# Two attention loops of a fused transformer kernel: a later point for the FFN and AV matmuls, and key blocks in plain order

### What does this kernel compute?

```python
x = x + attn_a(layernorm(x), w_q, w_k, w_v, w_o)   # causal, width 1024
x = x + ffn(layernorm(x), Win, bin_, W1, b1, W2, b2, Wout, bout)
x = x + attn_b(layernorm(x), Wq, Wk, Wv, Wo, gamma, beta)  # causal, 16 heads
x = x + ffn(layernorm(x), Win, bin_, W1, b1, W2, b2, Wout, bout)
# attention: softmax(mask(q k^T / sqrt(d))) v, with the mask lower-triangular
# ffn: s = x Win + bin_; h = relu(s*W1 + b1); g = sum(h*W2) + b2; out = g Wout + bout
```

### What does the change do?

In `phase_1b` the hook is issued after the scores of block 2 instead of block 1, and the AV matmuls follow the scores by three blocks instead of two. In `phase_2b` the key blocks of chunks 1 to 3 are taken in plain order, so that the four masked ones come last (chunk 0 has only masked blocks, and chunks 4 to 7 had this order).

```diff
-                if kc == 1 and post_kc0 is not None:
+                if kc == 2 and post_kc0 is not None:
                     post_kc0()
-                if kc >= 2:
-                    emit_avs(kc - 2)
-            if kcnt >= 2:
-                emit_avs(kcnt - 2)
-            emit_avs(kcnt - 1)
+                if kc >= 3:
+                    emit_avs(kc - 3)
+            for k_ in range(max(0, kcnt - 3), kcnt):
+                emit_avs(k_)
...
-                if npiece == 1:
-                    order = list(range(max(0, kcnt - 4), kcnt)) + \
-                            list(range(0, max(0, kcnt - 4)))
-                else:
-                    order = list(range(kcnt))
+                order = list(range(kcnt))
```

### What does the profiler show before the change?

How to read it: one execution, slowest core, us unless ns; L and a number is a source line. 1 busy time by engine, 2 the same in 40 slices (tenths; PEclk the granted TensorE clock), 3 DMA queues, 4 the chain that set the end, 5 groups by cost and what they waited for, 6 DMA issues and landing times.

```text
span 5255.9 us, 45857 instructions; the slowest of 8 cores (5228.1 to 5255.9 us)
## 1 busy us (share of the span) xinstructions
PE 3385.6 (64%) x14380; PEld 1275.1 (24%) x14380; DVE 1695.4 (32%) x3093; ACT 1944.2 (37%) x2677; POOL 555.6 (11%) x916
## 2 busy tenths in 40 slices
PE   1157777567788656777555556666676677677762
PEld 1022322344455322222111111111121122121210
DVE  3222121443322334433134443343323222222226
ACT  0012223222222222223334343545556647556750
POOL 1100000000000001001222121211111111001110
PEclk9978888778888777888566666767777777787875
DMA  8733333211101043433100101000010110110000
GB/s 204 192 104 123 125 112 114 75 61 45 55 31 33 33 141 122 136 121 114 56 20 25 41 27 42 34 23 29 33 37 22 34 45 16 39 40 26 33 24 22
DMA packets 219359, 343.27 MB, mean 65 GB/s; under 512 B 88755, under 2 KB 119475, under 8 KB 219126
## 3 DMA queue, kind: packets, MB, share of 16 engines
q1 hardware_dynamic: 140198, 242.80, 14.1%
q0 software_dynamic: 25552, 80.76, 4.5%
q10 hardware_dynamic: 53376, 16.78, 1.3%
HBM read 260.60 MB, written 75.50 MB: 64 GB/s over the span
## 4 chain that ended last, share of the span: by engine, by line
PE 40%; DVE 19%; ACT 18%; issue 10%; DMA 9%; POOL 3%; DVEq 1%; SPq 0%; ACTq 0%; POOLq 0%
ACT arena_b L1272 9%; PE psQ L684 8%; PE pc L724 5%; PE pc L1238 4%; ACT k_sb L1272 4%; PE psQ L1068 4%; POOL arena_b L1281 3%; PE psQ L1265 2%; PE psQ L1317 2%; PE pc L1058 2%; DVE stat L811 2%; PE psQ L1322 2%; DVE arena_b L808 2%; DVE k_sb L808 1%; DVE stat L569 1%
## 5 line engine op out<-in xcount | busy, mean ns | idle before, releaser
L1272 ACT ACTIVATE arena_b<-psQ,negC 128x1024 bf16<-128x1024 f32 x792 | 864.4, 1151 | 497.0 <-PE psQ L1265 446.3
L684 PE MATMUL psQ<-arena_b 128*128 128x512 bf16 x2048 | 572.0, 433 | 148.7 <-ACT arena_b L700 49.7
L1238 PE MATMUL pc<-arena_b,v_sb 128*65 128x512 bf16 x1584 | 560.3, 440 | 119.0 <-POOL arena_b L1281 112.2
L1265 PE MATMUL psQ<-arena_b 64*128 64x512 bf16 x1528 | 349.6, 448 | 297.6 <-ACT arena_b L1272 199.3
L1328 DVE COPY arena_f<-psQ 64x512 f32<-64x512 f32 x64 | 43.7, 682 | 1396.1 <-PE psQ L1317 1396.1
L1272 ACT ACTIVATE k_sb<-psQ,negC 128x1024 bf16<-128x1024 f32 x360 | 416.4, 1157 | 27.6 <-PE psQ L1265 27.4
L1281 POOL TENSOR_SCALAR_AFFINE_SELECT arena_b<-arena_b 128x512 bf16<-128x512 bf16 x368 | 246.3, 697 | 1074.8 <-ACT arena_b L1272 1071.3
L1068 PE MATMUL psQ<-arena_b,k_sb 128*128 128x256 bf16 x2176 | 317.6, 296 | 29.2 <-ACT arena_b L1073 20.3
L724 PE MATMUL pc<-arena_b 128*128 128x512 bf16 x1024 | 254.5, 415 | 99.9 <-DMA arena_b<-wvB_s 52.6
L684 PEld LDWEIGHTS psQ<-arena_b 128*128 128x128 bf16 x2048 | 202.7, 107 | 466.7 <-issue 325.2
L691 ACT ACTIVATE arena_b<-psQ 128x512 bf16<-128x512 f32 x256 | 152.7, 596 | 429.3 <-PE psQ L684 203.6
(11 more groups left out here) (173 smaller groups left out, 4103.1 us busy)
## 6 DMA issues: line engine op xcount, KB each, us to landing
arena_f<-x SPq DMA_DIRECT2D x64, 512.0 KB, 7.1
arena_f<-xs SPq DMA_DIRECT2D x64, 512.0 KB, 4.9
arena_b<-wkT_s SPq DMA_DIRECT2D x16, 1024.0 KB, 7.7
arena_b<-wqT_s SPq DMA_DIRECT2D x16, 1024.0 KB, 6.9
arena_b<-wvT_s SPq DMA_DIRECT2D x16, 1024.0 KB, 6.9
xs<-arena_f POOLq DMA_DIRECT2D x32, 512.0 KB, 3.7
arena_b<-wkB_s SPq DMA_DIRECT2D x16, 1024.0 KB, 7.7
arena_b<-wqB_s SPq DMA_DIRECT2D x16, 1024.0 KB, 7.7
```

Source lines behind the costliest of these rows:

```text
L684: p.op("tensor", lambda e_, b=bank, ws=wslot, dc=dc, ec=ec: e_.matmul(b.ap()[:, :], wbuf[:, ws, dc % 4, ec * 128:(ec + 1) * 128], lnxT[:, ...
L1238: p.op("tensor", lambda e_, hh=hh, kc=kc, h=h, att=att, pos=pos, kcnt=kcnt: e_.matmul(pb[4 + hh].ap()[0:65, :], v_sbB[:, kc, h, :], att, s ...
L1265: p.op("tensor", lambda e_, b=bank, hh=hh, ks=kslots[ksl], koff=koff, pr=pr: e_.matmul(b.ap()[:, :], ks[hh * 64:(hh + 1) * 64, koff:koff + ...
L1272: p.op("scalar", lambda e_, ap=AP2[pos % 3], half=half: e_.activation(ap[:, :, :], psQ.ap()[:, half * 1024:(half + 1) * 1024], AF.Exp, bia ...
```

### What were the times without the change?

| what | before |
|---|---|
| time, median of 2 runs | 5313.36 us (5265.5 and 5361.22) |
| time of the profiled execution | 5257.56 us |
| its span (slowest core) | 5255.9 us |
| busy: PE / ACT / DVE / POOL | 64% / 37% / 32% / 11% |
| mean granted TensorE clock, all cores | 0.774 to 0.778 |
| PE idle before the transposes L938, until DVE L840 | 147.8 us, 18 times |
| PE idle before AV L1238, until POOL L1281 (`arena_b` / `k_sb`) | 112.2 us, 144 times / 26.0 us, 46 times |
| PE idle before scores L1068, until ACT L1073 | 20.3 us, 14 times |

### Faster or slower?

Change in run time: -0.38%.

| | before | after |
|---|---|---|
| time, median of all runs | 5267.84 us (42 runs) | 5251.61 us (43 runs) |
| ratio of undisturbed runs, 95% interval | 1 | 0.9962 (0.9944 to 0.998) |
| core 2: span | 5255.9 us | 5228.9 us |
| core 2: mean granted TensorE clock | 0.775 | 0.785 |

The new kernel is 0.4% faster, about 20 us (11 to 29). In some executions, whatever the kernel, one half of the cores runs slower at a lower clock (cores 4 to 7 in the profiled execution after), so the ratio goes by undisturbed runs, core 2 is compared with core 2, and phases by the median of the eight cores.

A forecast was written before the change was run, and what follows sets the result against it. TensorE was taken to be held by waits for VectorE, ScalarE and GpSimd; 6 us won less 4 us lost gave about 2 us from 5258 us profiled. It took 5262 us, between this and the faster timed run, range 5225 to 5315 us.

The forecast's parts named there:

- 6 us won in the first attention loop: phase_1b: scores of block 2 issued into TensorE's LayerNorm gap win about 0.4 us in each of 15 chunks, 6 us.
- 4 us lost in the second: phase_2b: moving the masks of 24 pairs from head to tail loses 0.16 us net each, 4 us.
- 1.15 us won at the head: phase_2b, each of 24 pairs: the first AV no longer waits 1.15 us for GpSimd.
- 1.31 us lost at the tail: phase_2b, each of 24 pairs: denominators start 2.14 us after the last exponential instead of 0.83 us, 1.31 us more.
- a hook 0.6 us later: phase_1b: scores of block 2 push the hook from 1262.4 to about 1263.0; the ReLU-chain stop also ends 0.6 us later.
- one block of scores (1.03 us) ahead: phase_1b: when the ReLU-chain stop ends, one block of scores more is done, worth 1.03 us at that clock.
- a better clock from the shorter gap: TensorE: a better clock could give back some tens of microseconds; named as a possibility outside the sum.
- The deeper AV lag alone hides nothing: phase_1b: AV matmuls had almost no wait, so the deeper lag by itself gains nothing.
- slower by 31 us because the head wait turned into another one: phase_2b: head wait becomes a wait for ScalarE, phase_1b gives nothing; 24 times 1.31 us lost, so 5289 us.

### Why was the prediction right on the time and wrong on the reasons?

The time was forecast as 5262 us, no change that counts, and 5251.61 us was measured, 0.4% below the kernel before by the ratio of the runs. The sum behind it was 6 us won in the first attention loop and 4 us lost in the second. Measured were 9 us won and 14 us won. That the time came out near was partly luck: the forecast lacked both a gain of 30 us in six pairs of heads and most of a loss of 13 us in the others, which offset part of it.

- **The main cause is in the second attention loop, and the forecast missed it.** GpSimd's masks stood at the head of each pair of heads. In the second and sixth pair VectorE runs the gamma, beta and residual steps of the preceding LayerNorm epilogue there, on two inputs in SBUF. Beside them one mask took 1.40 us on average instead of about 0.61 us, and the first four AV steps of the second pair of chunk 2 waited 1.68, 1.52, 0.99 and 1.52 us for GpSimd. These AV steps came some 3 us apart and ran at the lower of TensorE's two clocks, 1.2 GHz (1.03 us for two matmuls, 0.62 us at 2.4 GHz): the granted clock of that pair was 0.58 (mean of 1.2 and 2.4 GHz stretches) against 0.72 after. With the masks moved to the tail the pair went from 37.0 to 30.4 us, half of it by shorter waits (3.31 us), half by faster matmuls (3.05 us). Over the three reordered chunks these pairs gave back 29.6 us.
- **Runs show that it is the two-input work.** With masks left at the head and the six instructions of those steps replaced by one-input reductions about as long (1.22 us), a mask took 0.67 us and the pair 30.1 us. With the new order in the second and sixth pair alone the kernel's time fell to 0.9949 of before (0.993 to 0.9969), and the second loop by 31 us. A reduction also writes only one column, so these runs don't tell the second input from the wide output.
- The Trainium skill, page "SBUF — State Buffer", section "Who interferes with whom", says that a VectorE instruction with two SBUF inputs contends with a GpSimd instruction that reads SBUF, and that a reduction never does on this chip. The traces agree: mask and two-input step both stretched (1.36 us for 0.59 us, 1.44 us for 1.23 us), mask and reduction did not (0.58 and 1.22 us). That it is the second input is what the page adds.
- **The step that failed** was to take one pair for all 24: 1.15 us won at the head, 1.31 us lost at the tail, 0.16 us net. It was read from the third pair of a chunk, where masks took 0.66 us. The 1.31 us at the tail was right (2.14 us measured, as in chunk 4), and other pairs did lose: 12.9 us over fifteen, 0.9 us each on average and not 0.16 us; it was uneven (7.0, 1.8 and 4.1 us in the three chunks), and why was not settled. The profile of the kernel before showed the hint, a mean mask of 697 ns over 368 of them where those of the long chunks took 608 ns.
- **In the first attention loop the mechanism held and a term was missing.** Expected was a hook 0.6 us later and one block of scores (1.03 us) ahead, 0.4 us per chunk. The hook came 0.54 us later. But with its gap partly filled TensorE rose to 2.4 GHz inside the hook, its Win matmuls took 1.03 us instead of 1.87 us, and the stop for the ReLU chain ended 0.27 us earlier instead of 0.6 us later. In the chunk shown that is 0.27 us and the block's 0.87 us from start to start, 1.14 us. The loop as a whole gained 9 us and not 15 times 1.14 us, since the clock did not rise in every hook: on cores 0 to 3 it did in 48 of 60, whose chunks gained 0.9 us on average, and the other 12 gained 0.2 us. Why it did not rise there was not settled. The forecast did name a better clock from the shorter gap, but as a way to end lower, and its sum had no term for it.
- **"The deeper AV lag alone hides nothing" was right and too mild.** With the later hook alone and the old lag the loop took 832.2 us, against 836.4 us with both and 845.4 us before. The lag moves AV work behind the stop for the ReLU chain, which grew from 1.25 us to 2.73 us in the chunk shown; with the later hook and the old lag there was no stop in that chunk. The 4 us are a difference between single traces, near the spread of their cores.
- **The way the time could have ended on the other side**, slower by 31 us because the head wait turned into another one, did not occur: after the change the first AV step of the pair ran with no wait.

### What carries over to other kernels?

When GpSimd instructions stand on TensorE's path, compare their duration pair by pair, not as a mean: where one of them is twice the usual, look at what VectorE runs at that moment, and keep them away from its two-input SBUF work, by order or by form. Move only the ones that collide; here six pairs gained 30 us and fifteen others lost 13 us of it by the same edit. Work moved into an idle gap can be worth more than its own time, since it may bring the faster clock earlier, but look at the next engine whose chain stops the loop (here ScalarE's ReLU chain) and keep as much ready work as possible ahead of it.

### What was not expected of the hardware?

- A mask of 128x512 bf16 on GpSimd took 0.59 us alone and 1.36 us (10.91 us for 8) beside VectorE's two-input additions and multiplications of 128x1024 f32, which themselves went from 1.23 us to 1.44 us.
- A one-input VectorE instruction collided too: in the kernel with the reductions the f32 `tensor_scalar` L840 took 1.24 us instead of 0.81 us where it met two masks, and those took 1.63 us instead of 1.18 us. The Trainium skill, in the same section of "SBUF — State Buffer", says that `tensor_scalar` can run in a mode that uses both ports and then contends; these rows agree.
- TensorE's granted clock in pair 2 of chunk 2 was 0.58 with AV steps spaced about 3 us apart and 0.72 with them 0.9 to 1.5 us apart: there a small wait in every step (3.31 us in all) went with as much again in slower matmuls (3.05 us).
